# Second expert stage: the second-layer product as three fp32r products, with the gated activation rounded on ScalarE and its remainder taken on POOL

## The chip, the core and the metric

One core of one Trainium2 chip runs the whole program in one launch. The metric is the time on the device in microseconds, the median of several runs. Of one more run the hardware profiler kept every instruction. All rows and durations come from that one profiled execution; times inside it count from the start of its span.

## What is computed

Two transformer layers over x of 16 x 256 tokens of 128 features, in float32. Each layer is an attention and a mixture of experts, each with a residual and a layer norm. The change is in the last part, the second mixture of experts: 16 experts of 96 units and one shared expert of 96 units. Cut to what matters, it is

```python
scores = sigmoid(x @ gate_w.T); sb = scores + gate_bias
# the best 2 of 4 groups (by the sum of their two best sb), in them the best 4 of 16 experts
w = scores[chosen] / (sum + 1e-20) * 2.5           # combine: 0 for the others
g = einsum('nh,eih->nei', x, w1);  u = einsum('nh,eih->nei', x, w3)
y = einsum('nei,ehi->nh', silu(g) * u * combine[:, :, None], w2)
shared = (silu(x @ ws1.T) * (x @ ws3.T)) @ ws2.T
x = layernorm(x + y + shared)
```

All experts are computed for all tokens; the gate is 0 where an expert is not chosen.

## The kernel before, in words

The program has four stages: an attention stage for the first two attentions, the first expert stage (`e1`), the third attention, and the second expert stage (`e2`, from about 1400 us of the span). Both expert stages come from one function, `expert_stage` (line 873); `gated` is true in the second.

In `e2` the 17 x 96 = 1632 hidden units are laid out as 13 chunks of 128 (the last has 96). Tokens go in 8 batches of 512 (`TOK`). For one batch and one chunk c, the work passes through the engines like this (PE is TensorE, ACT is ScalarE, DVE is VectorE):

- PE, `first_products` (L1126 to L1128): gate and up product of the first layer, each as three fp32r products (hi x hi, hi x lo, lo x hi), six instructions of 512 columns, into two PSUM banks. Two chunks are held at a time, so chunk c waits for `mixed_done` of chunk c-2.
- PE, `spread_gate` (L1142): one fp32r product that spreads the combine weights of a chunk over the partitions of the one bank `ps_gate`. It is issued one slot later than its chunk and waits until DVE's `scale` of the chunk before has read the bank.
- ACT, `activate` (L1238): Silu of the gate product, PSUM to SBUF.
- DVE, `mix` (L1448): activation times the up product, in PSUM. For the shared expert's chunk (c = 12) it writes `scaled` at once.
- DVE, `scale` (L1454): `mixed` times `ps_gate`, into `scaled`, a ring of four places and one more for chunk 12.
- PE, `second_product` (L1156): `scaled` times `w_out` in plain float32, accumulated over the 13 chunks in the one bank `ps_y`. A float32 product shows as two matmul records.

The order is written out by hand. Each engine runs its own copy of `step(t)`, which goes through 13 slots s; in a turn t, batch t ("new") is routed, batch t-1 ("cur") passes through the two layers, and batch t-2 ("old") is finished. The table `SLOTS_2` (line 857) says in which slot each other job stands: transposing x in slot 0, its copy in slot 1, logits in slot 1, DVE's `route_first` in 2, the group sums in 3 (`route_groups`), the group mask in 4 (`route_mask`), five rank steps of 128 x 1024 in 6 to 10 (L1331 to L1346), the weights in 11 (`route_weights`), the gates' transposes in 12. Of the old batch, y is transposed on PE in slot 4, DVE adds the residual and takes statistics in slot 5 (L1538, L1308 to L1315), POOL takes the power -0.5 (L1105), DVE applies the norm in slot 12 (L1320). In DVE's slot s stand `scale` of chunk s-1, `mix` of chunk s, then the other job. `BEHIND = 2` means that PE's second product of chunk c stands in slot c+2, behind the first products of that slot; those of chunks 11 and 12 stand in slots 0 and 1 of the next turn. ACT copies the finished `ps_y` to `y_t` (L1264) in slot 2, after its activation; PE's first second product of the next batch waits for that copy.

The 10 turns run as four turns written out, a loop of two rounds of two turns (turns 4 to 7), and two more written out; `BRING = 2` buffers of x, gates and y alternate. ACT loads a table before the sigmoid of the routing (L1277, slot 2) and again before the next Silu. ACT also issues the loads of all weights at the start of the stage, `w_out` (832 KB) last (L1296); SP moves x, the residual and y; POOL has nearly nothing to do in this stage.

## Time and profile before

| | us |
|---|---|
| median of 3 runs | 1748.24 (1743.94 to 1748.60) |
| the profiled execution | 1748.53 |
| its span, first to last instruction | 1746.8 |
| PE busy in the span | 1551.4 (89%) |
| DVE busy | 1292.9 (74%) |
| ACT busy | 1012.9 (58%) |
| POOL busy | 429.0 (25%) |
| mean granted TensorE clock | 0.96 of full |

How to read it: busy times add up the durations of an engine's instructions; register, branch and semaphore instructions are not in them. Matmuls are pipelined and their ends are modelled, so the distance of two starts says more of a product's price than its duration. A share over the whole span mixes four stages with different limits; what one stage is bound by is read from its own windows, from its timelines, and from the idle time before an instruction with the releaser that ended it. ACT and DVE instructions too start before the one ahead has written its last element, so a run of them is a little shorter than the sum of its durations.

### The profile page before, as it was taken

Reading aid. Unit: us, or ns where it says so; the run is one execution under the profiler, and the core shown is the slowest. Engines: PE = TensorE matmul, PEld = TensorE weight load, DVE = VectorE, ACT = ScalarE, POOL = GpSimd, SP = SyncE. Lnnn points to the kernel's source line nnn. Section 1 sums busy time; section 2 is a strip of 40 time slices with the busy share of each in tenths; the row PEclk is TensorE's granted clock in tenths of the full one; section 3 lists DMA queues with packets and bytes.
Section 4 is the critical chain, followed back from the end, with each engine's and each line's share of the span. In section 5 each row is a group of like instructions: output and inputs, shape, how many; then the busy total and the mean of one; then the engine's idle time right before and its main releaser. Section 6 shows DMA issues by size and latency. Waiting matters only on the chain. (4 is left out here: it accounts for less than half of the span.)

```text
span 1746.8 us, 33509 instructions
## 1 busy us (share of the span) xinstructions
PE 1551.4 (89%) x10241; PEld 1151.4 (66%) x10304; DVE 1292.9 (74%) x2825; ACT 1012.9 (58%) x1831; POOL 429.0 (25%) x723
## 2 busy tenths in 40 slices
PE   3999999999999839999999994999999739999997
PEld 2676676677777628778878873677777525555554
DVE  4788888777777447999989982677677447878775
ACT  1666676666666528888878881566666433333331
POOL 4000001255555421222212201334434400000000
PEclk9999999999999959999999995999999969999999
DMA  2111111212221140000000002212112030000000
GB/s 83 26 46 32 44 31 46 49 44 59 49 51 48 35 147 19 1 25 25 25 26 19 18 7 67 52 43 64 44 42 57 16 124 1 19 19 19 18 13 23
DMA packets 100713, 68.83 MB, mean 39 GB/s; under 512 B 9776, under 2 KB 98032, under 8 KB 100336
## 3 DMA queue, kind: packets, MB, share of 16 engines
q1 hardware_dynamic: 95328, 57.45, 12.9%
q10 hardware_dynamic: 4544, 6.26, 1.0%
q0 software_dynamic: 720, 3.67, 0.6%
q8 instruction: 56, 0.92, 0.2%
q14 instruction: 65, 0.53, 0.1%
HBM read 35.89 MB, written 10.49 MB: 27 GB/s over the span
## 5 line engine op out<-in xcount | busy, mean ns | idle before, releaser
L736 DVE TENSOR_REDUCE ab_neg_max<-ab_ps_max 128x2 f32<-128x512 f32 (+1 forms) x448 | 299.1, 687 | 108.3 <-PE ab_ps_max L532 58.8
L654 ACT ACTIVATE ab_probs<-ab_ps_exp 128x512 f32<-128x512 f32 (+1 forms) x512 | 270.6, 544 | 121.6 <-PE ab_ps_exp L514 63.9
L532 PE MATMUL ab_ps_max<-k_blocks,ab_q_stack 128*128 128x512 f32 x448 | 212.9, 477 | 22.2 <-DMA k_blocks<-ab_k_stack 18.2
L1468 DVE TENSOR_TENSOR e_hidden_lo<-e_hidden,e_hidden_hi 128x512 fp32r<-128x512 f32 x256 | 186.5, 745 | 36.2 <-ACT e_hidden_hi L1245 30.4
L514 PE MATMUL ab_ps_exp<-ab_q_shift,k_blocks 128*128 128x256 f32 x768 | 201.8, 320 | 3.1 <-ACT ab_probs L654 1.5
L1240 ACT ACTIVATE e_hidden<-e_ps_h,e_b_hidden 128x512 f32<-128x512 f32 x256 | 176.1, 688 | 44.1 <-PE e_ps_h L1128 38.6
L1126 PE MATMUL e_ps_h<-e_x_hi,e_w_hi 128*128 128x512 f32 (+1 forms) x464 | 186.4, 402 | 2.2 <-ACT e_hidden L1240 2.2
L1128 PE MATMUL e_ps_h<-e_x_hi,e_w_lo 128*128 128x512 f32 (+1 forms) x464 | 183.6, 396 | 0.0
L1127 PE MATMUL e_ps_h<-e_x_lo,e_w_hi 128*128 128x512 f32 (+1 forms) x464 | 183.5, 395 | 0.0
L736 DVE TENSOR_REDUCE c_neg_max<-c_ps_max 128x2 f32<-128x512 f32 (+1 forms) x192 | 129.2, 688 | 66.7 <-PE c_ps_max L537 40.5
L1238 ACT ACTIVATE e_hidden<-e_ps_h 128x512 f32<-128x512 f32 (+1 forms) x104 | 62.0, 597 | 196.0 <-PE e_ps_h L1128 195.9
L654 ACT ACTIVATE c_probs<-c_ps_exp 128x384 f32<-128x384 f32 x256 | 121.8, 491 | 66.3 <-PE c_ps_exp L512 61.0
L514 PEld LDWEIGHTS ab_ps_exp<-ab_q_shift,k_blocks 128*128 128x128 f32 x768 | 144.5, 192 | 20.1 <-ACT ab_probs L654 5.5
L1105 POOL TENSOR_TENSOR e_rstd<-e_var_eps,e_neg_half 128x4 f32<-128x4 f32 x16 | 17.1, 1068 | 464.2 <-DVE e_var_eps L1315 464.2
L1245 ACT ACTIVATE e_hidden_hi<-e_hidden 128x512 fp32r<-128x512 f32 x192 | 121.5, 633 | 6.1
L532 PEld LDWEIGHTS ab_ps_max<-k_blocks,ab_q_stack 128*128 128x128 f32 x448 | 85.5, 192 | 59.4 <-DVE ab_neg_max L736 34.7
L1156 PE MATMUL e_ps_y<-e_scaled,e_w_out 128*128 128x512 f32 (+1 forms) x208 | 106.5, 595 | 8.4 <-ACT e_y_t L1264 8.4
L1166 PE MATMUL e_ps_y<-e_hidden_hi,e_w_out_hi 128*128 128x512 f32 x256 | 102.6, 401 | 5.7 <-DVE e_w_out_lo L1529 2.8
L1448 DVE TENSOR_TENSOR e_mixed<-e_ps_h,e_hidden 128x512 f32<-128x512 f32 x96 | 66.2, 690 | 53.6 <-ACT e_hidden L1238 50.7
L1126 PEld LDWEIGHTS e_ps_h<-e_x_hi,e_w_hi 128*128 128x128 f32 (+1 forms) x464 | 88.2, 190 | 23.8 <-issue 6.0
L1128 PEld LDWEIGHTS e_ps_h<-e_x_hi,e_w_lo 128*128 128x128 f32 (+1 forms) x464 | 87.8, 189 | 20.5
L1168 PE MATMUL e_ps_y<-e_hidden_lo,e_w_out_hi 128*128 128x512 f32 x256 | 101.1, 395 | 0.0
(253 smaller groups left out, 3527.4 us busy)
## 6 DMA issues: line engine op xcount, KB each, us to landing
k_blocks<-ab_k_stack SPq DMA_DIRECT2D x64, 128.0 KB, 2.4
k_blocks<-c_k_stack SPq DMA_DIRECT2D x64, 128.0 KB, 2.4
e_x_res<-after_stage SPq DMA_DIRECT2D x24, 256.0 KB, 3.4
k_blocks<-ab_k_stack SPq DMA_DIRECT2D x128, 32.0 KB, 2.0
after_stage<-ab_y_out SPq DMA_DIRECT2D x32, 128.0 KB, 2.1
e_x_in<-after_stage SPq DMA_DIRECT2D x16, 256.0 KB, 3.3
e_w_raw<-in_e_first ACTq DMA_DIRECT2D x7, 512.0 KB, 7.0
ab_x_in<-x SPq DMA_DIRECT2D x16, 128.0 KB, 2.3
```

What stands on the lines that cost most here:

```text
L514: ins = pe.matmul(bank[:, kt * S:kt * S + S], keys, m.q_shift[:, b.r, G, :], start=(kt == 0), stop=True, skip_group_check=True)
L532: ins = pe.matmul(bank, queries, blocks, start=True, stop=not causal, skip_group_check=True)
L654: act.activation(m.probs[:, h % (2 * WG), 0:b.layer.EW], ps_exp[:, h % 2, 0:b.layer.EW], ACT.Exp, scale=SCALE).then_inc(exp_done, 1)
L736: dve.tensor_reduce(m.neg_max[:, qt, GH * G + heads.start:GH * G + heads.stop], ps_max[:, n % 2, :].rearrange("p (h k) -> p h k", h=nh), A ...
L1126: pe.matmul(out, w_hi[:, c, k, 0:rows], x_hi[:, b.r], start=True, stop=False)
L1127: pe.matmul(out, w_hi[:, c, k, 0:rows], x_lo[:, b.r], start=False, stop=False)
L1128: ins = pe.matmul(out, w_lo[:, c, k, 0:rows], x_hi[:, b.r], start=False, stop=True)
L1156: pe.matmul(ps_y[:, 0, :], w_out[0:rows, c, :], scaled[0:rows, place(c), :], start=(c == 0), stop=(c == chunks - 1)).then_inc(second_done, 1)
L1166: pe.matmul(out, w_out_hi[:, c, :], hidden_hi[:, c % HR, :], start=first_of, stop=False)
L1240: act.activation(hidden[:, place(c), :], ps_h[:, bank(b, c), :], ACT.Gelu, bias=b_hidden[:, c:c + 1]).then_inc(activated, 1)
L1245: act.activation(hidden_hi[:, c % HR, :], hidden[:, c % HR, :], ACT.Copy).then_inc(rounded, 1)
L1468: dve.tensor_tensor(hidden_lo[:, c % HR, :], hidden[:, c % HR, :], hidden_hi[:, c % HR, :].bitcast(F32), ALU.subtract).then_inc(rest_done, 1)
```

## The change

The second product becomes three fp32r products: `w_out` is split once at the start into a rounded part (ACT) and its remainder (POOL), and `scaled` of each chunk is rounded by ACT (`round_scaled`, two slots after its chunk, behind that slot's activation) and its remainder taken by POOL (`take_rest`). PE's second product now waits for POOL. `BEHIND` becomes 4, and y's transposes and statistics move from slots 4 and 5 to 6 and 7. The copy of `ps_y` stands in slot 4 ahead of the activation. ACT's first act is to wait for `w_out` and to round it. POOL's power for the norm stands between the remainders of chunks 5 and 6. `mix` no longer waits for the second product, except for chunk 12; `scale` waits for POOL to have read the place in the ring.

```diff
@@ -854,7 +854,7 @@
 
 
 SLOTS_1 = {"split_second": (1, 6, 14, 22), "split": (10, 17, 17, 17), "stats": 0, "norm": 3, "turn_x": 8, "route": 11, "rank": 13, "score": 14, "weigh": 18, "turn_y": 21, "stats_y": 24, "norm_y": 28, "turn_gates": 26}
-SLOTS_2 = {"split": (2, 12, 12, 12), "stats": 0, "norm": 0, "turn_x": 0, "route": 1, "score": 2, "turn_y": 4, "stats_y": 5, "rank": 6, "weigh": 11, "turn_gates": 12, "norm_y": 12}
+SLOTS_2 = {"split": (2, 12, 12, 12), "stats": 0, "norm": 0, "turn_x": 0, "route": 1, "score": 2, "turn_y": 6, "stats_y": 7, "rank": 6, "weigh": 11, "turn_gates": 12, "norm_y": 12}
 
 
 class Links:
@@ -902,7 +902,7 @@
     NX = 2 if norm_in else 1
     first = 4
     HR = 4
-    BEHIND = 2 if gated else 3
+    BEHIND = 4 if gated else 3
     DVE_ROUNDS = 1
     NW = 2 if gated else 1
     gates = chunks - 1 if gated else E
@@ -939,11 +939,13 @@
         if gated:
             w_out = sb("w_out", [P, chunks, D])
             scaled = sb("scaled", [P, 5, TOK])
+            scaled_hi = sb("scaled_hi", [P, 5, TOK], F32R)
+            scaled_lo = sb("scaled_lo", [P, 5, TOK], F32R)
             mixed = sb("mixed", [P, 4, TOK])
             y_t = sb("y_t", [P, TOK])
-        else:
-            w_out_hi = sb("w_out_hi", [P, chunks, D], F32R)
-            w_out_lo = sb("w_out_lo", [P, chunks, D], F32R)
+        w_out_hi = sb("w_out_hi", [P, chunks, D], F32R)
+        w_out_lo = sb("w_out_lo", [P, chunks, D], F32R)
+        if not gated:
             hidden_hi = sb("hidden_hi", [P, HR, TOK], F32R)
             hidden_lo = sb("hidden_lo", [P, HR, TOK], F32R)
             gate_wide = sb("gate_wide", [P, 2, TOK])
@@ -1020,6 +1022,7 @@
         raw2_hi, raw2_split = sem("raw2_hi"), sem("raw2_split")
         rounded, dve_rounded, gate_ready, rest_done, weighed, y_added = sem("rounded"), sem("dve_rounded"), sem("gate_ready"), sem("rest_done"), sem("weighed"), sem("y_added")
         res_ready, out_rstd = sem("res_ready"), sem("out_rstd")
+        scaled_rounded, scaled_rest, out_hi, out_split = sem("scaled_rounded"), sem("scaled_rest"), sem("out_hi"), sem("out_split")
 
         block = ctx.enter_context(nc.Block())
 
@@ -1084,6 +1087,12 @@
             pool.wait_ge(cleared, 3)
             pool.wait_ge(loaded_first, 16 * 2)
 
+            def take_rest(b, c):
+
+                rows = P if c < chunks - 1 else last_rows
+                pool.wait_ge(scaled_rounded, b.counted(chunks, c + 1))
+                pool.tensor_tensor(scaled_lo[0:rows, place(c), :], scaled[0:rows, place(c), :], scaled_hi[0:rows, place(c), :].bitcast(F32), ALU.subtract).then_inc(scaled_rest, 1)
+
             def step(t):
                 if norm_in and t.there():
                     pool.wait_ge(in_eps, t.counted(1, 1))
@@ -1096,6 +1105,17 @@
 
                     pool.wait_ge(to_score, t.counted(1, 1))
                     pool.tensor_tensor(weight[:], base[:], shifted[:], ALU.pow).then_inc(score_done, 1)
+                if gated:
+                    cur, old = t.back(1), t.back(2)
+                    if t.i is None and t.c == 0:
+                        pool.wait_ge(out_hi, 1)
+                        pool.tensor_tensor(w_out_lo[:], w_out[:], w_out_hi[:].bitcast(F32), ALU.subtract).then_inc(out_split, 1)
+                    for s in range(2):
+                        if old.there():
+                            take_rest(old, chunks - 2 + s)
+                    for s in range(2, 8):
+                        if cur.there():
+                            take_rest(cur, s - 2)
                 b = t.back(2)
                 if b.there():
                     if norm_in:
@@ -1103,6 +1123,10 @@
                         pool.tensor_tensor(x_res[:, 0, b.r], x_res[:, 0, b.r], x_res[:, 1, b.r], ALU.add).then_inc(res_ready, 1)
                     pool.wait_ge(out_eps, b.counted(1, 1))
                     pool.tensor_tensor(rstd[:, 1], var_eps[:, 1], neg_half[:], ALU.pow).then_inc(out_rstd, 1)
+                if gated:
+                    for s in range(8, chunks):
+                        if cur.there():
+                            take_rest(cur, s - 2)
 
             run_turns(pool, step, first, NB, NB + 2, BRING)
 
@@ -1147,13 +1171,12 @@
                         if positive(count := b.counted(1, 0)):
                             pe.wait_ge(y_copied, count)
                         if b.i is None and b.c == 0:
-                            pe.wait_ge(second_loaded, 16)
-                    if c == gates:
-                        pe.wait_ge(mixed_done, b.counted(chunks, c + 1))
-                    else:
-                        pe.wait_ge(scaled_done, b.counted(SCALED, c + 1))
+                            pe.wait_ge(out_split, 1)
+                    pe.wait_ge(scaled_rest, b.counted(chunks, c + 1))
                     rows = P if c < chunks - 1 else last_rows
-                    pe.matmul(ps_y[:, 0, :], w_out[0:rows, c, :], scaled[0:rows, place(c), :], start=(c == 0), stop=(c == chunks - 1)).then_inc(second_done, 1)
+                    pe.matmul(ps_y[:, 0, :], w_out_hi[0:rows, c, :], scaled_hi[0:rows, place(c), :], start=(c == 0), stop=False)
+                    pe.matmul(ps_y[:, 0, :], w_out_lo[0:rows, c, :], scaled_hi[0:rows, place(c), :], start=False, stop=False)
+                    pe.matmul(ps_y[:, 0, :], w_out_hi[0:rows, c, :], scaled_lo[0:rows, place(c), :], start=False, stop=(c == chunks - 1)).then_inc(second_done, 1)
                 else:
                     g, first_of, last_of = c // per_gate, c % per_gate == 0, c % per_gate == per_gate - 1
                     if first_of:
@@ -1244,6 +1267,17 @@
                             act.wait_ge(second_done, count)
                         act.activation(hidden_hi[:, c % HR, :], hidden[:, c % HR, :], ACT.Copy).then_inc(rounded, 1)
 
+            def round_scaled(b, c):
+
+                rows = P if c < chunks - 1 else last_rows
+                if c == gates:
+                    act.wait_ge(mixed_done, b.counted(chunks, c + 1))
+                else:
+                    act.wait_ge(scaled_done, b.counted(SCALED, c + 1))
+                if positive(count := b.counted(chunks, place_used(c) + 1)):
+                    act.wait_ge(second_done, count)
+                act.activation(scaled_hi[0:rows, place(c), :], scaled[0:rows, place(c), :], ACT.Copy).then_inc(scaled_rounded, 1)
+
             def copy_gate(b, g):
                 act.wait_ge(spread, b.counted(gates, g + 1))
                 if positive(count := b.counted(E, g - 1)):
@@ -1252,16 +1286,23 @@
 
             def step(t):
                 new, cur, old = t, t.back(1), t.back(2)
+                if gated and t.i is None and t.c == 0:
+                    act.wait_ge(second_loaded, 16)
+                    act.activation(w_out_hi[:], w_out[:], ACT.Copy).then_inc(out_hi, 1)
                 for s in range(chunks):
-                    if cur.there():
-                        activate(cur, s)
-                        if not gated and s % per_gate == 1:
-                            copy_gate(cur, s // per_gate)
                     if gated and s == BEHIND and old.there():
                         act.wait_ge(second_done, old.counted(chunks, chunks))
                         if positive(count := old.counted(1, 0)):
                             act.wait_ge(y_turned, count)
                         act.activation(y_t[:], ps_y[:, 0, :], ACT.Copy).then_inc(y_copied, 1)
+                    if cur.there():
+                        activate(cur, s)
+                        if not gated and s % per_gate == 1:
+                            copy_gate(cur, s // per_gate)
+                    if gated and s < 2 and old.there():
+                        round_scaled(old, chunks - 2 + s)
+                    if gated and s >= 2 and cur.there():
+                        round_scaled(cur, s - 2)
                     if s == slots["turn_x"] + 1 and new.there():
                         act.wait_ge(xt_done, new.counted(1, 1))
                         if positive(count := new.counted(1, 0)):
@@ -1442,8 +1483,9 @@
 
                 dve.wait_ge(activated, b.counted(chunks, c + 1))
                 rows = P if c < chunks - 1 else last_rows
-                if positive(count := b.counted(chunks, place_used(c) + 1)):
-                    dve.wait_ge(second_done, count)
+                if c == gates:
+                    if positive(count := b.counted(chunks, place_used(c) + 1)):
+                        dve.wait_ge(scaled_rest, count)
                 dst = mixed[:, place(c), :] if c < gates else scaled[0:rows, place(c), :]
                 dve.tensor_tensor(dst, ps_h[0:rows, NW * bank(b, c) + 1, :], hidden[0:rows, place(c), :], ALU.mult).then_inc(mixed_done, 1)
 
@@ -1451,6 +1493,8 @@
 
                 dve.wait_ge(mixed_done, b.counted(chunks, c + 1))
                 dve.wait_ge(spread, b.counted(gates, c + 1))
+                if positive(count := b.counted(chunks, place_used(c) + 1)):
+                    dve.wait_ge(scaled_rest, count)
                 dve.tensor_tensor(scaled[:, place(c), :], mixed[:, place(c), :], ps_gate[:, 0, :], ALU.mult).then_inc(scaled_done, 1)
 
             def rest(b, c):
```

## Rows read from the trace of the kernel before

**Rows 1.** Windows of the stage, one batch: PE, PEld, DVE, ACT, POOL busy; PEclk, DMA, GB/s.

```profile
1551.50:1591.60 40.10, 35.97 (x136) 23.05 (x136) 30.46 (x73) 12.64 (x22) 1.01 (x1) 1.00 0.07 20
```

**Rows 2.** Groups by line of the second expert stage: busy, mean ns; idle before and releaser.

```profile
L1156 PE MATMUL e_ps_y<-e_scaled,e_w_out 128*128 128x512 f32 x192 | 98.5, 595 | 8.4 <-ACT e_y_t L1264 8.4
```

**Rows 3.** Timeline of that turn, PE: start us, us, engine, line, tiles, count [idle before].

```profile
1559.80 0.50 PE L1142 MATMUL e_ps_gate<-e_gate_t,e_sel 128*128 128x512 f32 x1 [1.16 <-DVE e_scaled L1454]
...
1571.64 0.50 PE L1142 MATMUL e_ps_gate<-e_gate_t,e_sel 128*128 128x512 f32 x1
...
1572.22 0.40 PE L1127 MATMUL e_ps_h<-e_x_lo,e_w_hi 128*128 128x512 f32 x1
...
1572.45 0.39 PE L1128 MATMUL e_ps_h<-e_x_hi,e_w_lo 128*128 128x512 f32 x1
...
1574.12 0.51 PE L1142 MATMUL e_ps_gate<-e_gate_t,e_sel 128*128 128x512 f32 x1
...
1576.69 0.50 PE L1142 MATMUL e_ps_gate<-e_gate_t,e_sel 128*128 128x512 f32 x1
```

**Rows 4.** Timeline of the same turn, DVE.

```profile
1556.98 0.69 DVE L1448 TENSOR_TENSOR e_mixed<-e_ps_h,e_hidden 128x512 f32<-128x512 f32 x1 [2.79 <-ACT e_hidden L1238]
...
1559.06 0.69 DVE L1454 TENSOR_TENSOR e_scaled<-e_mixed,e_ps_gate 128x512 f32<-128x512 f32 x1
...
1562.45 0.69 DVE L1454 TENSOR_TENSOR e_scaled<-e_mixed,e_ps_gate 128x512 f32<-128x512 f32 x1
...
1565.86 0.69 DVE L1454 TENSOR_TENSOR e_scaled<-e_mixed,e_ps_gate 128x512 f32<-128x512 f32 x1
...
1568.20 0.68 DVE L1454 TENSOR_TENSOR e_scaled<-e_mixed,e_ps_gate 128x512 f32<-128x512 f32 x1
```

**Rows 5.** Timeline, ACT: a turn written out (first row), then the loop's turn.

```profile
1515.09 1.28 ACT L1238 ACT_TABLE_LOAD   x1
...
1554.96 1.28 ACT L1238 ACT_TABLE_LOAD   x1 [1.34 <-PE e_ps_h L1128]
...
1576.06 0.60 ACT L1238 ACTIVATE e_hidden<-e_ps_h 128x512 f32<-128x512 f32 x1 [1.88 <-PE e_ps_h L1128]
```

**Rows 6.** Timeline of the stage's start, and its DMA issue (KB, us to landing).

```profile
1405.58 0.45 ACTq L1296 DMA_DIRECT2D e_w_out<-in_e_second  x1
...
1408.65 0.60 ACT L1269 ACTIVATE e_x_t<-e_ps_turn 128x512 f32<-128x512 f32 x1 [15.56 <-PE e_ps_turn L1206]
...
1409.14 0.59 ACT L1272 ACTIVATE e_x_hi<-e_ps_turn 128x512 fp32r<-128x512 f32 x1
...
1413.12 1.04 ACT L1286 ACTIVATE e_w_hi<-e_w_raw 128x1024 fp32r<-128x1024 f32 x1
...
e_w_out<-in_e_second ACTq DMA_DIRECT2D x1, 832.0 KB, 9.1
```

**Rows 7.** Timeline of the stage's end: last second products and the copy of y.

```profile
1734.52 2.74 PE L1156 MATMUL e_ps_y<-e_scaled,e_w_out 128*128 128x512 f32 x6
...
1737.30 0.60 ACT L1264 ACTIVATE e_y_t<-e_ps_y 128x512 f32<-128x512 f32 x1 [1.98 <-PE e_ps_y L1156]
```

**Rows 8.** Source view of a two-operand POOL line: ns min/median/max.

```profile
L1092 POOL TENSOR_TENSOR e_x_norm<-e_x_norm,e_wide x8: 1261/2004/2010, 628.6 to 957.5; 128x512 f32<-128x512 f32 x8
```

**Rows 9.** Timelines where POOL and DVE overlap: first expert stage, last attention stage.

```profile
722.18 5.55 POOL L1098 TENSOR_TENSOR e_weight<-e_base,e_shifted 128x32 f32<-128x32 f32 x1 [9.49 <-DVE e_shifted L1363]
...
726.91 0.42 DVE L1338 TENSOR_TENSOR e_equal<-e_equal,e_before 128x256 f32<-128x256 f32 x1
...
727.71 1.37 POOL L1103 TENSOR_TENSOR e_x_res<-e_x_res 128x512 f32<-128x512 f32 x1
...
727.85 1.51 DVE L1342 TENSOR_TENSOR e_greater<-e_greater,e_equal 128x256 f32<-128x256 f32 x1
...
1195.57 0.64 POOL L436 TENSOR_SCALAR_AFFINE_SELECT c_probs<-c_probs 128x512 f32<-128x512 f32 x1
...
1195.66 0.41 DVE L815 TENSOR_TENSOR c_v_ones<-c_ps_small,c_wide 128x256 f32<-128x256 f32 x1
```

## Prediction

> **What bounds the kernel now.** I read the windows of the second expert stage first [rows 1]: a batch of 512 tokens takes 40.1 us in the loop, TensorE (PE) is busy 36.0 of it at full granted clock, VectorE (DVE) 30.5, ScalarE (ACT) 12.6, POOL 1.0. So PE looks like the bound and POOL like free room, and that is the picture to test. In the groups by line the second product has two records a chunk, and PE stood 8.4 us before it for the copy of ps_y, 1.2 in each of seven turns [rows 2]. The timelines of the turn that begins at 1551 us say what ends last in each slot. On PE [rows 3] an undisturbed slot is 2.48 us (1571.64 to 1574.12): seven one-pass products, one every 0.232 us, leave 0.86 for the float32 product. But PE also waits, 1.16 us for DVE's scaled before slot 5. On DVE [rows 4] the reader sees why: between mix and scale stand the other jobs of the slot, group sums in slot 3, the mask in slot 4, y_sum with its statistics in slot 5, then one rank step in each of slots 6 to 10. From scale to scale, less 0.60 for each of scale and mix, that is 2.19 us for the mask, 2.21 for y_sum, 1.14 for a rank step; the group sums, from mix at 1556.98, are 1.48.
>
> Call T(s) the gate product that opens slot s on PE. From T(s): 1.94 us to the activation (1574.12 to 1576.06), 0.64 to mix (behind the table load: 1554.96 + 1.28 + 0.64 is 0.1 short of mix at 1556.98), 0.60 to the next DVE instruction, then the slot's other job E, then scale, and 0.74 from its start to the gate product of slot s+2 [rows 3 to 5]. So T(s+2) is at least T(s) + 3.92 + E. With a rank step this is 5.06 us for two slots; PE alone would need 4.96. The trace has 1571.64 to 1576.69, 5.05. **So DVE's other job, not PE, sets the pace in slots 3 to 10**, by little in the rank slots and by much in slots 3 to 5.
>
> **The change part by part.** The sum is made against the profiled execution, 1748.5 us (span 1746.8), which stands 0.3 us above the median of the runs, 1748.24.
>
> *Three fp32r products for one float32.* 3 x 0.232 = 0.70 for 0.86, 0.16 us less in each of 104 chunks: 16.6 us if PE set the pace everywhere. The third weight load hides under the product before it, as those of the first layer do, which follow one another every 0.23 us [rows 3]. *The copy of y moved two slots back* and ahead of the activation frees PE's wait of 1.2 us in 7 turns. But both only shorten PE's own slot, to 2.32. The loop through DVE does not contain the second product, so a rank slot still takes 2.53 us.
>
> *Full turns without the new POOL work (turns 2 to 7).* The loop body (turns 4 to 7), from T(2) = 0: ACT now has a rounding where the copy of y stood, then two table loads of 1.28 with the sigmoid between [rows 5], and activates chunk 3 at 5.9; mix 6.5, group sums, scale 8.6, T(5) = 9.3. Before, PE's wait came first and the second table load waited for PE's products after it (1554.96): 10.7. So 1.4 less. T(6) follows 3.4 later as before (mask). Slot 5 no longer has y_sum: T(7) = T(6) + 2.32 + 0.44 for the transposes, but DVE can't use that gap, as mix 6 waits for PE and ACT. y_sum and statistics now stand in slot 7 behind a rank step: E = 3.3, T(9) = T(6) + 10.0 where it was 8.4. Slots 8 to 12 run at the old pace. By rows_ready the turn has lost 1.5, and in slot 1 the rounding of the old chunk 12 delays x_t by 0.5, of which PE feels about 0.3. Net +0.3 a turn, 4 turns: +1.2. In the turns written out (2 and 3) the second table load doesn't wait for PE (1515.09), so it lay under PE's work already and nothing is gained there: +2.0 each, +4.0. Turn 1 has no old batch: +0.8. Turn 8 has no new batch and so no routing: here PE does set the pace, 13 x 0.16 and the copy's 1.2 less, y_sum's stall 0.4 more: -3.0.
>
> *The wait for w_out.* The new first act of ACT is to wait for w_out, and everything of the first batch is queued behind it. Its transfer is issued at 1405.58 and takes 9.1 us [rows 6], so it lands at 1414.7; rounding 1664 columns costs about 1.6 (1024 cost 1.04). The copy x_t then starts at 1416.4, not 1408.65. The path from x_t by logits, sigmoid, routing and gates to the first product at 1428 has no slack, so **+7.7**. A gain is excluded, as nothing on ACT comes earlier; 6.5 to 9 bounds it by the landing. POOL's subtraction of 1664 columns (4.1 by the 512-column row) ends some 15 us before PE asks for it, and costs nothing.
>
> *The end.* After the last first-layer product PE needed 2.8 us to the copy of y (1734.52 to 1737.30) [rows 7]. Now three remainders (chunks 10 to 12) stand on POOL, 1.26 us each: activation 0.2, rounding to 1.29, POOL until 5.15, last product 5.9, copy 6.2. **+3.4**.
>
> Sum so far: 7.7 + 0.8 + 4.0 + 1.2 - 3.0 + 3.4 = +14.1, 1762.6 us.
>
> *POOL's remainders against DVE.* A 128x512 subtraction of two SBUF operands takes POOL 1.26 us alone, 2.0 when it meets DVE [rows 8]; one a slot fits (2.3), and the products wait four slots, so PE doesn't wait for it. What it does to DVE is in [rows 9]: a DVE instruction with both operands in SBUF takes 0.42 us, and 1.51 when POOL's addition began 0.14 us before it; it ended 0.28 after POOL. Those with an operand in PSUM don't suffer: 0.41 beside POOL's 0.64 [rows 9]. So mix and scale go free; the route chain and four of the five rank steps don't, and they are DVE's path. Where do they meet? The remainder of chunk s-2 starts when its rounding ends: 0.49 to the next activation (1408.65 to 1409.14 [rows 6]) + 0.60 + some 0.08 to be released, 1.17 us after the activation of chunk s. The slot's other job starts 0.64 + 0.60 = 1.24 after it. POOL is first, by 0.07. In slot 3 the group sums (nine small two-operand instructions) are cut by the remainders of chunks 1 and 2, for the second follows by 0.2: +2.5, T(5) = 11.8 for 9.3. Slot 4: POOL comes after the mask, 0. Slots 6 and 8: +1.2 each; slots 7 and 9, where DVE is late and POOL mostly done: +0.4 each; of this some is taken up by PE's own slot, 2.5 in all. Slot 11: +1.0 in the chain of weights, which the gates' transposes wait for. **6.0 a turn, turns 1 to 7: +42**. Bounds: the four rank meetings hang on 0.07 us; if DVE is first they cost 0, so 3.5 a turn, +24; if each costs a whole 1.26, 8.5 a turn, +60. I take 42, as the rows put POOL first.
>
> POOL's power behaves otherwise: inside its 5.55 us DVE's two-operand step took its usual 0.42 [rows 9], so the 1.0 us power of each turn [rows 1], now followed by rank steps, is left at 0. The Trainium skill, SBUF — State Buffer, section Who interferes with whom, has a stricter rule: a DVE instruction with two SBUF inputs contends with any GpSimd instruction that reads SBUF, and the loser is blocked for that whole instruction. The trace agrees for the addition and not for the power.
>
> Total: 1762.6 + 42 = **1804.6 us**.
>
> **The rivals.** *No meeting* (0.25): DVE is ahead or the small steps slip between; DVE's loop, the wait for w_out and the end remain: 1762.6. For it: the margin of 0.07 us in the rank slots. Against: the group sums last longer than the gap. *PE sets the pace* (0.07), the other side: busy 36 of 40 us speaks for it. It holds where E is under 2 x 2.32 - 3.92 = 0.72. Then 16.6 and 8.4 are gained, 7.7 and 3.4 paid: 1734.6. Against: PE's waits for scaled in the rows, and the 5.05 of two rank slots. *Gain and cost cancel* (0.06): part of that gain without the meeting, 1744 to 1753. *The products aren't shorter*: at 0.86 for three, only turn 8 would feel it, 2 us, inside every range here. *POOL's power holds DVE too* (0.05): 1.0 us more in each of seven turns, 1811.6; the 0.42 inside the power speaks against it, and it is the stricter rule named above.
>
> **How the numbers follow.** The meeting without that has 0.57: by its bounds 1786.6 to 1822.6. The range goes from the no-meeting case, 1760, to 1820; that leaves out the two fast cases and the top of the bounds. The likeliest case's own range is 1786 to 1820. A difference within 0.3% is what a measurement of this kernel can't tell from none. Faster is the PE rival, 0.07; same 0.06; slower the rest, 0.87.
>
> **What would show it.** Right: the copy x_t of the first batch starts at about 1416; DVE's L1331 to L1342 (1024 columns) have a mean near 2 us where it was 1.22, mix and scale keep 0.69; three fp32r products of 0.70 a chunk; the batches' windows are near 46 us; PE waits in the gate product for scaled, not in the second product for the remainder; the time from the last first-layer product to y_t is about 6 us. Wrong: rank steps at 1.22 (no lock, near 1763); windows under 38 us and no PE wait for DVE (the fast rival); x_t still at 1409; PE waiting for POOL in the second products, which would make POOL the bound.

## The result, and the profile after

The changed kernel takes 1825.91 us (median of 4 runs, 1822.8 to 1830.71), the kernel before 1747.36 beside it: ratio 1.0455, interval 1.0427 to 1.0483. That is 78.6 us slower, 21 above the forecast and 6 above the top of its range. The profiled execution took 1826.22, span 1824.5. In what follows, a difference between two changed kernels that were measured at different times is taken from their ratios to the kernel before, times 1747; each ratio is known to some 0.2%, so such a difference to about 4 to 6 us.

The busy times on the page of the profile:

```profile
PE 1569.0 (86%) x10345; PEld 1195.5 (66%) x10408; DVE 1349.5 (74%) x2825; ACT 1067.7 (59%) x1936; POOL 566.1 (31%) x828
```

DVE runs 2825 instructions as before, but 56.6 us longer (1292.9 before). The second expert stage begins at about 1405 us. The windows of four of its batches, to be held against the 40.1 us of [rows 1]:

```profile
core 0: us, PE busy (x) PEld busy (x) DVE busy (x) ACT busy (x) POOL busy (x), PEclk, DMA share, GB/s
1495.00:1542.50 47.50, 36.98 (x150) 27.54 (x149) 37.61 (x74) 19.35 (x34) 17.76 (x14) 0.93 0.06 17
1542.50:1591.20 48.70, 38.02 (x153) 28.17 (x151) 37.61 (x74) 19.34 (x34) 17.71 (x14) 0.93 0.06 17
1591.20:1641.70 50.50, 38.91 (x147) 29.44 (x148) 38.31 (x74) 19.30 (x34) 17.72 (x14) 0.86 0.06 16
1641.70:1690.80 49.10, 38.03 (x153) 27.95 (x151) 37.89 (x74) 19.39 (x35) 17.73 (x14) 0.93 0.06 17
```

A turn costs 7 to 10 us more, and 7 to 8 of that stand as busy time of DVE (37.6 to 38.3 where 30.5). The granted clock is no longer full (0.86 to 0.93). Which DVE instructions grew, by line and form (busy us, mean ns):

```profile
L1490 DVE TENSOR_TENSOR e_mixed<-e_ps_h,e_hidden 128x512 f32<-128x512 f32 x96 | 66.0, 688 | 69.8 <-ACT e_hidden L1261 69.8
...
L1372 DVE TENSOR_TENSOR e_greater<-e_logits 128x1024 f32<-128x1024 f32 x8 | 17.5, 2192 | 0.1
L1379 DVE TENSOR_TENSOR e_equal<-e_equal,e_before 128x1024 f32<-128x1024 f32 x8 | 17.0, 2128 | 0.0
L1383 DVE TENSOR_TENSOR e_greater<-e_greater,e_equal 128x1024 f32<-128x1024 f32 x8 | 14.3, 1785 | 0.0
...
L1375 DVE TENSOR_TENSOR e_equal<-e_logits 128x1024 f32<-128x1024 f32 x8 | 12.2, 1525 | 0.0
...
L1387 DVE TENSOR_REDUCE e_rank<-e_greater 128x64 f32<-128x1024 f32 x8 | 9.6, 1206 | 0.0
...
L1413 DVE TENSOR_TENSOR e_logits<-e_shifted,e_gate_bias 128x64 f32<-128x64 f32 x8 | 9.5, 1182 | 0.0
L1448 DVE TENSOR_SCALAR e_chosen<-e_rank 128x64 f32<-128x64 f32 x8 | 9.3, 1160 | 0.0
```

The four two-operand rank steps, 1.22 us before, have 2.19, 2.13, 1.79 and 1.53 (mean 1.91); the reduction, with one operand, keeps 1.21, and `mix`, with one operand in PSUM, 0.69. So POOL's subtraction and DVE meet as forecast. Some rows were not forecast. The largest is the expert choice L1448: 128x64 with **one** operand in SBUF, it takes 1.16 us where it took 0.19. Three more one-operand rows grew less: the scalar operation on the weights to 0.55 and the cast of the gates to 0.32 us, both from 0.20, and the norm of y to 0.43 from 0.34. The place of the choice, slot 11, in the timelines of POOL and DVE:

```profile
1571.19 1.29 POOL L1094 TENSOR_TENSOR e_scaled_lo<-e_scaled,e_scaled_hi 128x512 fp32r<-128x512 f32 x1 [1.46 <-ACT e_scaled_hi L1279]
1573.48 1.26 POOL L1094 TENSOR_TENSOR e_scaled_lo<-e_scaled,e_scaled_hi 128x512 fp32r<-128x512 f32 x1 [0.99 <-ACT e_scaled_hi L1279]
```

```profile
1571.23 1.30 DVE L1448 TENSOR_SCALAR e_chosen<-e_rank 128x64 f32<-128x64 f32 x1
...
1573.50 1.32 DVE L1458 TENSOR_TENSOR e_weight<-e_weight,e_total_w 128x64 f32<-128x64 f32 x1
```

Two instructions of some 0.2 us begin 0.04 and 0.02 us behind a subtraction and end with it. DVE's weights are the end of a chain on which PE waits. What PE does after such waits is in its timeline (only instructions with idle time ahead of them) and in the windows of the same stretch:

```profile
1575.59 0.66 PE L1245 MATMUL e_ps_turn<-e_ident,e_gate_rows 128*128 128x128 f32 x4 [2.64 <-DVE e_gate_rows L1479]
...
1595.82 0.80 PE L1166 MATMUL e_ps_gate<-e_gate_t,e_sel 128*128 128x512 f32 x1 [2.96 <-DVE e_scaled L1498]
...
1611.92 0.79 PE L1166 MATMUL e_ps_gate<-e_gate_t,e_sel 128*128 128x512 f32 x1 [2.42 <-DVE e_scaled L1498]
```

```profile
1595.80:1598.80 3.00, 2.98 (x7) 2.40 (x8) 2.57 (x11) 0.00 (x0) 0.00 (x0) 0.50 0.00 0
1598.80:1601.80 3.00, 3.00 (x9) 2.29 (x9) 1.81 (x3) 1.12 (x2) 1.27 (x1) 0.54 0.00 0
1601.80:1604.80 3.00, 3.00 (x17) 2.47 (x16) 1.49 (x2) 1.12 (x2) 0.93 (x1) 1.00 0.02 5
...
1611.90:1615.30 3.40, 3.38 (x8) 2.71 (x9) 3.29 (x3) 0.00 (x0) 1.61 (x2) 0.51 0.01 2
```

In the turn of rows 1 and 3, before the change, PE's longest wait was 1.25 us, for the copy of y, and the clock stayed full. Now PE stands 2.96 us before 1595.82, and for the next 5 us or so the granted clock is 0.50, the lower of its two levels (1.2 GHz): 7 to 9 products in 3 us, where 17 run at full clock. The same follows the pause of 2.42 us. It does not follow every pause: behind the 2.64 us before 1575.59 the clock stayed full for the next 8 us. Nor does every fall follow a long pause: from 1584.5 to 1588.0 the clock was 0.51, and PE's longest wait in those 8 us was 1.06, for `x_t`. The start, on ACT, and the end, on PE, of the changed kernel, and the end of the kernel before:

```profile
1405.79 0.46 ACTq L1337 DMA_DIRECT2D e_w_out<-in_e_second  x1
1414.62 1.59 ACT L1291 ACTIVATE e_w_out_hi<-e_w_out 128x1664 fp32r<-128x1664 f32 x1 [21.36 <-DMA e_w_out<-in_e_second]
1416.12 0.58 ACT L1310 ACTIVATE e_x_t<-e_ps_turn 128x512 f32<-128x512 f32 x1
```

```profile
1808.55 0.39 PE L1152 MATMUL e_ps_h<-e_x_hi,e_w_lo 128*96 128x512 f32 x1
```

```profile
1734.29 0.40 PE L1128 MATMUL e_ps_h<-e_x_hi,e_w_lo 128*96 128x512 f32 x1
```

The copy `x_t` comes 10.33 us after the issue of `w_out`'s load where it came 3.07 [rows 6]: 7.3 later. The last copy of y starts at 1814.96, 6.4 us after the start of the last first-layer product. From the same point it was 3.0 us before (1734.29 to 1737.30), so the end costs 3.4.

### The profile page after: what moved, and what is told of

Its sections match the earlier page's. It is cut to its first block and busy times, and to the rows that moved or that the text cites. A ratio compares the mean times of both kernels' runs of the same rounds, so it can differ in the third digit from the quotient of the medians.

```text
span 1824.5 us, 34087 instructions
## 1 busy us (share of the span) xinstructions
PE 1569.0 (86%) x10345; PEld 1195.5 (66%) x10408; DVE 1349.5 (74%) x2825; ACT 1067.7 (59%) x1936; POOL 566.1 (31%) x828
## 5 line engine op out<-in xcount | busy, mean ns | idle before, releaser
L532 PE MATMUL ab_ps_max<-k_blocks,ab_q_stack 128*128 128x512 f32 x448 | 214.9, 482 | 20.2 <-DMA k_blocks<-ab_k_stack 16.6
L1094 POOL TENSOR_TENSOR e_scaled_lo<-e_scaled,e_scaled_hi 128x512 fp32r<-128x512 f32 (+1 forms) x104 | 133.7, 1286 | 232.1 <-ACT e_scaled_hi L1279 232.1
L1150 PE MATMUL e_ps_h<-e_x_hi,e_w_hi 128*128 128x512 f32 (+1 forms) x464 | 193.6, 417 | 2.2 <-ACT e_hidden L1263 2.2
L1151 PE MATMUL e_ps_h<-e_x_lo,e_w_hi 128*128 128x512 f32 (+1 forms) x464 | 190.8, 411 | 0.0
L1152 PE MATMUL e_ps_h<-e_x_hi,e_w_lo 128*128 128x512 f32 (+1 forms) x464 | 190.0, 409 | 0.0
L736 DVE TENSOR_REDUCE c_neg_max<-c_ps_max 128x2 f32<-128x512 f32 (+1 forms) x192 | 129.0, 687 | 65.8 <-PE c_ps_max L537 40.5
L1166 PE MATMUL e_ps_gate<-e_gate_t,e_sel 128*128 128x512 f32 x160 | 74.7, 467 | 53.1 <-DVE e_scaled L1498 52.2
L1490 DVE TENSOR_TENSOR e_mixed<-e_ps_h,e_hidden 128x512 f32<-128x512 f32 x96 | 66.0, 688 | 69.8 <-ACT e_hidden L1261 69.8
L1152 PEld LDWEIGHTS e_ps_h<-e_x_hi,e_w_lo 128*128 128x128 f32 (+1 forms) x464 | 92.1, 198 | 21.9
L1150 PEld LDWEIGHTS e_ps_h<-e_x_hi,e_w_hi 128*128 128x128 f32 (+1 forms) x464 | 93.0, 200 | 20.4 <-ACT e_hidden L1263 3.1
L1151 PEld LDWEIGHTS e_ps_h<-e_x_lo,e_w_hi 128*128 128x128 f32 (+1 forms) x464 | 92.3, 199 | 20.7
```

Of the source, the lines that this page charges most:

```text
L532: ins = pe.matmul(bank, queries, blocks, start=True, stop=not causal, skip_group_check=True)
L736: dve.tensor_reduce(m.neg_max[:, qt, GH * G + heads.start:GH * G + heads.stop], ps_max[:, n % 2, :].rearrange("p (h k) -> p h k", h=nh), A ...
L1094: pool.tensor_tensor(scaled_lo[0:rows, place(c), :], scaled[0:rows, place(c), :], scaled_hi[0:rows, place(c), :].bitcast(F32), ALU.subtrac ...
L1150: pe.matmul(out, w_hi[:, c, k, 0:rows], x_hi[:, b.r], start=True, stop=False)
L1151: pe.matmul(out, w_hi[:, c, k, 0:rows], x_lo[:, b.r], start=False, stop=False)
L1152: ins = pe.matmul(out, w_lo[:, c, k, 0:rows], x_hi[:, b.r], start=False, stop=True)
```

## The experiments

Sixteen kernels. The first theory after the result: the meetings of POOL and DVE cost more than 42 us, and PE's slow clock is part of that. Rivals: the loop without meetings was summed too low, or something other than the meetings.

**e1_pool_writes_only.** In `take_rest`:

```diff
-pool.tensor_tensor(scaled_lo[...], scaled[...], scaled_hi[...], ALU.subtract).then_inc(scaled_rest, 1)
+pool.tensor_tensor(spare[:, c, :], neg_half[:], neg_half[:], ALU.mult)
+pool.memset(filled[0:rows, place(c), :], 0.0)
+pool.memset(scaled_lo[0:rows, place(c), :].bitcast(F32), 0.0).then_inc(scaled_rest, 1)
```

> The changed kernel with POOL's subtraction replaced by a 4-column product and two fills of 128x512 that read nothing (about 1.3 us together): the remainder is left out (taken as 0), all waits and all products stay. If POOL's reads hold DVE, the four 1024-column rank steps are back at 1.22 us, L1413 and L1448 at 0.2, the batches' windows fall from 48 to about 41 us, PE's clock stays at full in them, and the time is 1760 to 1768. If instead the order of the slots and ACT's longer queue make the loss, the rank steps may be short but the time stays above 1805. If the clock falls by itself, with no pause of PE, it stays at 0.86 to 0.93 in the windows.

Measured: 1788.25 us, ratio 1.0231 (1.0214 to 1.0248): 20 us or more above what was expected. The two fills take 0.53 us each. The rank steps are back near 1.22, but not everything is free. Its timelines of POOL and of DVE:

```profile
1575.94 0.53 POOL L1097 MEMSET e_filled<- 128x512 f32 x1
...
1601.58 0.53 POOL L1097 MEMSET e_filled<- 128x512 f32 x1
1602.04 0.53 POOL L1098 MEMSET e_scaled_lo<- 128x512 f32 x1
1604.10 0.20 POOL L1096 TENSOR_TENSOR e_spare<-e_neg_half 128x4 f32<-128x4 f32 x1 [1.54 <-ACT e_scaled_hi L1283]
1604.23 0.53 POOL L1097 MEMSET e_filled<- 128x512 f32 x1
1604.69 0.53 POOL L1098 MEMSET e_scaled_lo<- 128x512 f32 x1
```

```profile
1575.85 0.23 DVE L1417 TENSOR_TENSOR e_logits<-e_shifted,e_gate_bias 128x64 f32<-128x64 f32 x1
1576.11 0.19 DVE L1422 TENSOR_TENSOR e_small<-e_logits 128x32 f32<-128x32 f32 x1
...
1601.49 1.13 DVE L1452 TENSOR_SCALAR e_chosen<-e_rank 128x64 f32<-128x64 f32 x1
...
1604.15 1.11 DVE L1481 CAST e_gate_rows<-e_weight 128x64 fp32r<-128x64 f32 x1
```

The two-operand steps at 1575.85 and 1576.11 take 0.23 and 0.19 us beside the fills, so a fill does not hold them. The choice and the cast, one operand each, take 1.13 and 1.11 and end with the second fill; beside the 128x4 product alone (e9 below) both take 0.20, so the fills hold them. So there are two kinds of meeting in these traces: POOL's subtraction, which reads, holds DVE's two-operand instructions; the subtraction and also a fill, which only writes, can hold DVE's one-operand scalar operation and cast. The Trainium skill, SBUF — State Buffer, section Who interferes with whom, has both: two SBUF inputs contend with a GpSimd instruction that reads, not with one that only writes, and copy, cast and tensor_scalar can enter modes that take the shared ports altogether. The trace agrees in what is held and what is not (0.23, 1.13 and 1.11 us above); it doesn't show in which mode an instruction ran.

**e2_pool_waits.** The complete kernel; in seven slots POOL's subtraction waits until DVE's step of that slot is done:

```diff
+AFTER = {3: 5, 4: 14, 6: 15, 7: 16, 8: 17, 9: 18, 11: 27}
 pool.wait_ge(scaled_rounded, b.counted(chunks, c + 1))
+if s in AFTER and t.there():
+    pool.wait_ge(chained, t.counted(CHAIN, AFTER[s]))
```

> The changed kernel, complete, with one wait more: in slots 3, 4, 6 to 9 and 11 POOL starts its remainder only when DVE's routing step of that slot has ended. If the meeting is the cause, this alone gives 1760 to 1775 (like the run without reads, less what POOL delays). If POOL's lateness were what counts, later remainders make it slower than 1826, and PE waits for scaled_lo in the second products by over 20 us in total.

Measured: 1773.11 us, ratio 1.0149 (1.0132 to 1.0166). Three windows, each from one copy of y to the next:

```profile
1526.40:1566.90 40.50, 34.04 (x149) 25.41 (x149) 31.40 (x74) 19.22 (x34) 17.61 (x14) 1.00 0.07 20
1566.90:1607.80 40.90, 34.06 (x149) 25.40 (x149) 31.50 (x74) 19.33 (x35) 17.65 (x14) 1.00 0.07 20
1607.80:1651.30 43.50, 37.14 (x149) 27.73 (x149) 31.34 (x74) 19.19 (x34) 17.64 (x14) 0.92 0.07 18
```

POOL does the same work (17.6 us a window), DVE is back at 31.4, and the batch at 40.5 to 40.9. So the meetings in these seven slots, with all that follows from them, are 1.0455 - 1.0149, 53 us of the loss. The third window is longer, at a clock of 0.92. PE paused in each of the three while DVE did y_sum and its statistics in slot 7, for 2.33, 2.39 and 2.39 us; the last two:

```profile
1582.97 0.50 PE L1170 MATMUL e_ps_gate<-e_gate_t,e_sel 128*128 128x512 f32 x1 [2.39 <-DVE e_scaled L1502]
...
1623.79 0.79 PE L1170 MATMUL e_ps_gate<-e_gate_t,e_sel 128*128 128x512 f32 x1 [2.39 <-DVE e_scaled L1502]
```

Only behind the third did the clock fall (0.57 from 1623 to 1626). The length of the pause alone doesn't decide it; what does, these runs don't show.

**e3_w_out_later** and **e4_y_back** undo one part each: ACT's rounding of `w_out` moves to slot 4 of the first turn (POOL's subtraction to the turn after); y's transposes and statistics go back.

```diff
-if gated and t.i is None and t.c == 0:
-    act.wait_ge(second_loaded, 16); act.activation(w_out_hi[:], w_out[:], ACT.Copy).then_inc(out_hi, 1)
 for s in range(chunks):
+    if gated and s == 4 and t.i is None and t.c == 0:
+        act.wait_ge(second_loaded, 16); act.activation(w_out_hi[:], w_out[:], ACT.Copy).then_inc(out_hi, 1)
```

```diff
-"turn_y": 6, "stats_y": 7
+"turn_y": 4, "stats_y": 5
```

> The changed kernel with the rounding of w_out moved from ACT's first act to slot 4 of turn 0, and POOL's subtraction of it to the start of turn 1. If the wait for the transfer is worth what the sum says, x_t of the first batch starts at 1408.7 again and the time is 1818, 7.7 less. If the start has slack, or POOL's 3.7 us now stand in the way of the first remainders, no change beyond 2 us.

> The changed kernel with y's transposes and statistics back in slots 4 and 5. By the sum the move cost some 1.5 us in each of six turns: 1817. If the slot order is the main loss (DVE's 3.3 us behind a rank step), 30 us or more come back: under 1796. If the meetings decide alone, nothing changes: 1826.

Measured: 1824.34, ratio 1.0425 (1.0376 to 1.0475), and 1812.37, ratio 1.0374 (1.0357 to 1.0391). The first can't be told from the changed kernel. The second is 14 us better, more than the 9 by the sum.

**e5_filler.** Ten products without use fill PE's pause:

```diff
+if s == 5 and new.there():
+    pe.wait_ge(lo_ready, new.counted(1, 1))
+    for i in range(10):
+        pe.matmul(ps_turn[:], w_hi[:, 0, 0, :], x_hi[:, cur.r], start=True, stop=True)
 spread_gate(cur, s - 1)
```

> The changed kernel with ten extra products per turn (into the transposition tile, their result overwritten) put on PE ahead of the gate product of chunk 4 in the turns that have a turn ahead, where PE paused 2.96 us for DVE in the profile of after. The products of after are left in. If the halved granted clock that follows the pause is a cost of its own (0.50 from 1595.8 to 1601.2), PE stays at the full clock in the slots after it and the run is 4 to 12 us faster than 1826, with PEclk near 1.00 behind that pause and 0.50 still behind the one near 1611.9. If the pauses alone cost time and the clock behind them is covered by DVE's work, the time is within 2 us of 1826; if the ten products themselves reach past the end of DVE's work, it is slower.

Measured: 1822.86, ratio 1.042 (1.0398 to 1.0442). PE's timeline in that run:

```profile
1594.40 2.48 PE L1201 MATMUL e_ps_turn<-e_x_hi,e_w_hi 128*128 128x512 f32 x10
1597.56 0.50 PE L1166 MATMUL e_ps_gate<-e_gate_t,e_sel 128*128 128x512 f32 x1 [0.67 <-DVE e_scaled L1502]
1597.89 0.39 PE L1150 MATMUL e_ps_h<-e_x_hi,e_w_hi 128*128 128x512 f32 x1
...
1598.35 0.40 PE L1152 MATMUL e_ps_h<-e_x_hi,e_w_lo 128*128 128x512 f32 x1
...
1612.19 0.50 PE L1166 MATMUL e_ps_gate<-e_gate_t,e_sel 128*128 128x512 f32 x1 [2.44 <-DVE e_scaled L1502]
...
1626.23 0.66 PE L1249 MATMUL e_ps_turn<-e_ident,e_gate_rows 128*128 128x128 f32 x4 [2.48 <-DVE e_gate_rows L1483]
```

```profile
1627.50:1630.50 3.00, 3.00 (x9) 2.22 (x9) 1.62 (x5) 1.14 (x3) 0.13 (x1) 0.50 0.32 87
```

Behind the filled pause the products run at full speed (0.46 us from the first to the third), so at this place the clock falls with the pause and not without it. The time falls by 3 us at the medians, 6 by the ratios, with intervals that overlap. PE, quick again, waits for the held rank steps. But the run does not price the slow clock as a whole: behind the pause of 2.48 us before 1626.23 the clock is now 0.50, where behind the same pause of the changed kernel (2.54 us before 1626.98) it stayed full, and the mean clock of the span rises only from 0.943 to 0.952.

**e6_waits_slot_11, e11_waits_6_9, e13_waits_3_4_11, e15_waits_3_4, e16_waits_3_to_9** are e2 with the waits in some slots alone (`AFTER` cut to the slots in the name).

> The changed kernel, where POOL's subtraction waits for DVE's routing step in slot 11 alone (expert choice and weights); the waits of slots 3, 4 and 6 to 9 are not there. The prediction priced slot 11 at 1.0 us a turn; the trace of after shows 2.2 (4.17 us from the choice to the weights where 1.9). By the prediction's price the time is 1826 - 7 = 1819; by the trace's 1826 - 15 = 1811; if more hangs on the chain from the weights to the turned gates (PE waited 2.6 us for the gate rows), 1800 to 1808. If the other meetings decide alone, within 3 us of 1826.

> The changed kernel, where POOL waits for DVE's routing step in slots 6 to 9 alone (the rank steps). The prediction priced these meetings at 2.5 us net a turn (17.5 in seven turns), as it let PE's own slot take up a part: 1808. The trace of after shows 3.6 us a turn in the four steps (2.33, 1.63, 2.21 and 2.33 for 1.22 each): if all of it falls on the turn, with a little for the clock, 25 to 30 less, 1796 to 1801. If the group sums and the weights decide alone, within 5 us of 1826.

> The changed kernel, where POOL waits for DVE's routing step in slots 3, 4 and 11, not before the rank steps: of the meetings only those of slots 6 to 9 are left. All waits together gave 1773. By the prediction's 2.5 us a turn for the rank steps this is 1773 + 17.5 = 1790; by the 3.6 us of the trace, in full, 1798, and above that if the pauses of the rank slots also halve the clock. If the rank meetings cost as little as their removal alone brought (5.5), 1776 to 1780.

> The changed kernel, where POOL waits in slots 3 and 4 alone, so that the group sums are not cut; the rank steps and the weights stay held. The prediction priced the group sums at 2.5 us a turn: 1826 - 17.5 = 1808. With the first pause of PE gone too, and with it the halved clock behind it, more: by the trace 2.1 a turn, 15, and 3 for the clock, 1808 as well; if the rank meetings then come to the path in the place of the slow PE, only 5 to 10 less, 1816 to 1821.

> The changed kernel, where POOL waits in slots 3, 4 and 6 to 9, not in slot 11: of the meetings only that with the expert choice and the weights is left. By the prediction's 1.0 us a turn 1773 + 7 = 1780; by the 2.2 us of the trace 1773 + 15 = 1788; its removal alone brought 12, which gives 1785 if it doesn't interact with the others.

| meetings removed | us | ratio (interval) |
|---|---|---|
| none | 1825.91 | 1.0455 (1.0427 to 1.0483) |
| slots 6 to 9 (e11) | 1820.32 | 1.0413 (1.0396 to 1.0430) |
| slot 11 (e6) | 1813.91 | 1.0380 (1.0361 to 1.0399) |
| slots 3, 4 (e15) | 1806.26 | 1.0317 (1.0298 to 1.0336) |
| 3, 4, 6 to 9 (e16) | 1798.71 | 1.0278 (1.0255 to 1.0300) |
| 3, 4, 11 (e13) | 1789.05 | 1.0228 (1.0210 to 1.0245) |
| all (e2) | 1773.11 | 1.0149 (1.0132 to 1.0166) |

e15 and e13 came where the prediction's prices put them, e6 between the prediction's price and the trace's, e11 within a microsecond of the case that the rank steps bring nothing, and e16 over 10 us above the highest value expected. Two of the three are worth less when they go first than when they go last. Rank steps: 7 us first (e11), 14 last (e13 to e2). Slot 11: 13 first (e6), 23 last (e16 to e2). The group sums are 24 first (e15); no run removes them last. The three first removals add up to 24 + 13 + 7 = 44, all together give 53. With 4 to 6 us of noise on each difference only that of slot 11 is clear of it, so the table alone doesn't show that one cost covers another. The trace of e11 does, by line and form and in its windows:

```profile
L1379 DVE TENSOR_TENSOR e_equal<-e_logits 128x1024 f32<-128x1024 f32 x8 | 9.9, 1239 | 0.0
```

```profile
1594.80:1597.80 3.00, 2.96 (x9) 2.35 (x10) 2.57 (x11) 0.21 (x1) 0.00 (x0) 0.64 0.00 0
1597.80:1600.80 3.00, 3.00 (x12) 2.35 (x11) 1.80 (x3) 1.06 (x3) 1.29 (x1) 0.79 0.02 5
```

The four rank steps are back at 1.22 to 1.24 us and DVE's busy time fell by 22.8 us (1326.7 where 1349.5), yet the run gains 6 to 7. PE is busy all through these stretches at a clock of 0.64 to 0.79, and DVE's idle time before `mix` grew from 69.8 to 82.4 us: it now waits for a slow PE, by way of ACT. In e16 the held choice or cast of slot 11 makes PE stand before the gates' transposes, and the clock falls behind that:

```profile
1615.97 0.83 PE L1249 MATMUL e_ps_turn<-e_ident,e_gate_rows 128*128 128x128 f32 x4 [2.15 <-DVE e_gate_rows L1483]
```

```profile
1616.00:1619.00 3.00, 3.00 (x10) 2.52 (x11) 2.16 (x6) 0.60 (x1) 0.00 (x0) 0.55 0.00 0
```

**e14_waits_6_9_filler** is e11 and e5 in one.

> The changed kernel with POOL's waits in slots 6 to 9 and with the ten extra products of the earlier run in PE's pause of slot 5. The waits alone brought 5.5 us, the products alone 3.1. If the halved clock and the rank meetings cover one another, both together bring more than the sum of the two: 12 to 22, 1804 to 1814. If not, the sum, 8.6: 1817, or less, as the ten products take time themselves.

Measured: 1810.28, ratio 1.0356 (1.0336 to 1.0376). At the medians 15.6 us, where the two alone sum to 8.6; by the ratios 17 where 13. It points to the cover, and at a scatter of 4 us doesn't prove it by itself.

**e7_waits_y_back** (e2 and e4) and **e8_all_three** (with e3 as well) repair the change part by part.

> POOL waits for DVE's routing step in slots 3, 4, 6 to 9 and 11 (1773 in the run before), and besides, the turning of y and its statistics go from slots 6 and 7 back to 4 and 5, as in the kernel before. The statistics lay ahead of a gate multiplication of DVE in the slot in which PE paused 2.39 us and its clock then fell to 0.5 in turns 5 and 6. If that is where the 10 us above the sum without meetings (1762.6) come from, the time is 1757 to 1764 and the windows of turns 5 and 6 are near 40.5 us, as those of turns 2 to 4. If the y work only moves its delay to another slot, 1770 to 1775.

> As the run with the waits and the y work back, and the rounding of the second-layer weights on ACT moved from the start of the stage to slot 4 of its first turn. With the meetings gone the 7.5 us that the rounding holds the start should now be got back in full: 1750 to 1757. If they are given back later, as when the rounding alone was moved (1824 for 1826), within 2 us of the run without it.

Measured: 1766.35, ratio 1.0103 (1.0083 to 1.0122), and 1760.86, ratio 1.0072 (1.0055 to 1.0089). The y work back brings 7 to 8 us, and PE's longest wait for `scaled` in the turns of the loop falls from 2.4 to 0.9 us; the rounding later brings 5 to 6 of the 7.3 us at the start. Both fall 2 to 4 short of what was expected, and even the repaired change is 0.7% slower than the kernel before.

**e9_no_rest** and **e10_no_rest_all** leave the remainder out:

```diff
-pool.tensor_tensor(scaled_lo[...], scaled[...], scaled_hi[...], ALU.subtract).then_inc(scaled_rest, 1)
+pool.tensor_tensor(spare[:, c, :], neg_half[:], neg_half[:], ALU.mult).then_inc(scaled_rest, 1)
...
-pe.matmul(ps_y[:, 0, :], w_out_hi[0:rows, c, :], scaled_lo[0:rows, place(c), :], start=False, ...)
+pe.matmul(ps_y[:, 0, :], w_out_hi[0:rows, c, :], scaled_hi[0:rows, place(c), :], start=False, ...)
```

> The changed kernel without POOL's remainders: POOL does a 128x4 product in place of each 128x512 subtraction, and the third fp32r product reads the rounded operand a second time, so the remainder's part of the result is left out and the rest is as in the change. It is the case that the prediction called no meeting. By its sum 1762.6. If what the run with POOL's waits kept above that (1773) is not POOL's waiting but the y work ahead of the scale in slot 7 and the clock that falls behind that pause, 1768 to 1775, with windows of 40.5 us in turns 2 to 4 and 43 to 44 in turns 5 and 6. If POOL's own waiting made the difference, 1761 to 1765. If PE set the pace, 1734.6 to 1740.

> The run without POOL's remainders (left out as there), with the y work back in slots 4 and 5 and the rounding of the weights moved to slot 4 of the first turn: what the fp32r products themselves could bring at best. The run with all three repairs and the remainders took 1761. If DVE's loop sets the pace, the shorter products bring nothing in the turns with routing: 1747 to 1757. If PE set the pace wherever DVE's other job is short, 1732 to 1742. If it stays at 1758 to 1762, the meetings left over in the run with the waits cost nothing.

Measured: 1767.72, ratio 1.0128 (1.0103 to 1.0153), and 1752.61, ratio 1.0024 (1.0014 to 1.0033). The first lies 5 us above the sum's 1762.6, by the case in which y's work, and not POOL's waiting, makes what e2 keeps. With next to no work on POOL and both other repairs the kernel with three fp32r products is still 4 us slower than the one with a float32 product: no net saving shows. Against e8, which differs in POOL's subtraction, its waits and the operand of the third product, e10 is 8 us faster, so what is left of the remainders after the repair still costs time. In e8, by line and form:

```profile
L1365 DVE TENSOR_SCALAR e_y_out<-e_y_sum,e_mean_var,e_rstd 128x128 f32<-128x128 f32 x32 | 17.9, 616 | 1.2 <-POOL e_rstd L1129 1.2
L1387 DVE TENSOR_TENSOR e_greater<-e_greater,e_equal 128x1024 f32<-128x1024 f32 x8 | 13.7, 1713 | 0.0
```

In e10 these take 0.34 and 1.23 us. The put-off subtractions of e8 meet other instructions of DVE: the norm of the old batch, one operand, in slot 12, and the fourth rank step. And the copy of the last y comes 6.4 us after the start of the last first-layer product in e8, 4.3 in e10.

**e12_before_copy_first** changes the kernel before in one place: in ACT's slot 2 the copy of y goes ahead of the activation.

```diff
 for s in range(chunks):
+    if gated and s == BEHIND and old.there():
+        ...
+        act.activation(y_t[:], ps_y[:, 0, :], ACT.Copy).then_inc(y_copied, 1)
     if cur.there():
         activate(cur, s)
```

> The kernel before, unchanged but for the copy of y, which ACT does ahead of the activation of its slot, where it came behind it. PE stood 1.2 us for this copy in each of seven turns (8.4 us). If PE's wait is on the path there, 1739 to 1743; if DVE's loop in slots 3 to 5 takes it up, as the prediction's reading of the pace has it, within 3 us of 1747.

Measured: 1740.89, ratio 0.9959 (0.9946 to 0.9973), 7 us faster. PE's wait for the copy, some 1.2 us before the first second product of seven batches [rows 2], is gone. The 7 us are most of its 8.4: this wait was on the path, and DVE's loop did not take it up. The kernel beats both others, and e10, which has the copy in front too, is 11 us slower.

## Why the prediction was wrong in size

**Right: the sign and, in the main, the mechanism.** DVE's jobs set the pace in the slots with routing; the rival in which PE does, and the shorter products bring 16.6 us, is refuted by e10. (In slot 2 PE's wait for the copy was on the path too, as e12 shows.) The meeting exists, takes the instructions that the prediction named, and spares `mix` and `scale`. The start is 7.3 us late (7.7 forecast), the end takes 6.4 us (some 6), 3.4 more than before, as summed. PE waits for `scaled` at the gate product (52.2 us over the run, 12.2 before) and hardly for POOL's remainder (1.7 us in the second products, all at the end). Three fp32r products start 0.23 us apart, 0.70 a chunk.

**Wrong: the 42 us for the meetings, which are 53.** In the order e15, e13, e2, the three parts of that sum are worth:

| part, 7 turns | forecast | removed in this order |
|---|---|---|
| group sums, slots 3 and 4 | 17.5 | 24 |
| weights, slot 11 | 7 | 16 (23 as the last one left) |
| rank steps | 17.5 | 14 |

The step that failed most is the slot 11 term, "+1.0 in the chain of weights". It counted two-operand instructions alone; the trace shows the one-operand choice held too (1.16 for 0.19), two meetings in the slot rather than one, and behind them PE standing for the gates. The step "of this some is taken up by PE's own slot, 2.5 in all" for the rank steps held in kind: they grew by 22 us in all, 3.2 a turn as summed, and 14 of that (7 when they go first) came to the path. The group sums themselves grew nearly as forecast, from 1.48 to 3.6 us, 2.1 for 2.5, some 15 us in seven turns; what makes their removal worth 24 no run separates. The slow clock behind the pause that they cause is the likely part, not shown.

**Missing: PE's clock.** The sum prices a late DVE by its own delay and lets PE go on at 0.232 us a product. The rows show PE at 0.50 for some 3 to 6 us after its pauses of 2.42 and 2.96 us. For the same 10345 records PE is busy 1569.0 us in the changed kernel and 1545.6 in e2. How much of that 23 us lies on the path, and how much of the 11 us above 42 it is, no run isolates: e5 fills one pause a turn and gains 3 to 6 us, while the clock falls elsewhere.

**Wrong: the loop without meetings, 14.1 us, which is 22 to 26** (e9, e2). Start and end were right, so the miss is in the turns, for which the sum has 3.0. Five of them, from the first copy of y (in turn 2) to the sixth (in turn 7), in the profiled executions:

| kernel | first copy starts | sixth copy starts | five turns, us |
|---|---|---|---|
| before | 1474.51 | 1670.70 | 196.2 |
| e2 | 1485.97 | 1694.61 | 208.6 |
| e8 | 1483.30 | 1686.75 | 203.5 |
| e10 | 1482.98 | 1681.52 | 198.5 |

From e2 to e8 y's work goes back: 5 of the 12 us (e7, too, has 203.6), and 7 to 8 over the run by e7. The sum set 1.6 us for it against 1.4 gained at the copy; in e2 it makes PE pause some 2.4 us in slot 7, in some turns with the slow clock behind. From e8 to e10 POOL's subtractions go: another 5. In e8 they still meet the norm, at which the prediction did not look, and the fourth rank step. The last 2 stay in e10. One price in them was too low: PE's wait for `x_t`, which ACT's rounding of the old chunk 12 delays, is 7.3 us in all there and was 3.2 before, 0.6 more in each of seven turns where the sum has 0.3. And the gain at the copy came in part: PE still waits for it 0.7 us a turn in e7 (4.4 us in six).

The two misses, 11 and 8 to 12, cover the 21 us between 1804.6 and 1825.9; as both are taken from e2 or e9, they must. The range ended at 1820, just under an upper bound of 1822.6 that let each rank meeting cost a whole subtraction but left slot 11, the clock and the loop as they were.

## What to carry to other kernels

An idle POOL is not free room for work on SBUF tiles: ask which DVE instructions will stand beside it, two-operand ones and one-operand scalar operations and casts alike, and where DVE's chain ends. If the work has to go there, let POOL wait for the step that it would hold; here that gave back 53 of 79 us, and the run without any remainders (e9) was only some 4 us faster, within the noise. Then look where the waiting instruction lands: with the other repairs in place the remainders still cost 8 us (e8 to e10), in part by meeting the norm and a later rank step. And look for small orderings first: moving one copy ahead of one activation, in the kernel before, brought 7 us where the large change brought a loss.
